# A two-layer attention and gated-MLP kernel without the 24 unread products of constants ahead of its first transposes

## The chip, the cores and the metric

The kernel runs on all 8 cores of one Trainium2 chip, each core on its own half of the queries of one sequence. There is no exchange between the cores. Times are device microseconds of the slowest core. The profile is one execution, read on its slowest core, core 4; cores 0 to 3 are one die and 4 to 7 the other.

## The reference, cut to what matters

Four sequences of 1024 tokens with 128 features go through two layers. In each the output of an attention block is multiplied by a SiLU gate from a feed-forward block and added to x.

```
x = L0_attn_x
xn = _layernorm(x, axis=-1)
s = _L0_attn_ref(xn, ...)            # _ln, 16 heads of 8: banded softmax attention + linear attention, then an MLP
g = _silu(_L0_ffn_ref(xn, ...))      # ternary weights, gelu, layernorm
x = x + s * g
xn = _layernorm(x, axis=-1)
s = _L1_attn_ref(xn, ...)            # 16 heads of 64, causal softmax attention
g = _silu(_L1_ffn_ref(xn, ...))      # 4-bit block quantisation of activations and weights
x = x + s * g
```

The change lies in the first microseconds, where layer 0 computes `xn`, its second normalisation `xa`, and `xa @ Wqkv_a`.

## The kernel before

The kernel is written engine by engine: one block each for SyncE, GpSimd, ScalarE, VectorE and TensorE, with instructions in an order fixed by hand and semaphores between them. A core holds one sequence as 8 tiles of 128 tokens (`T = 8`, two halves of `TQ = 4` tiles), with keys for all tokens and, in layer 1, queries for every second tile.

The front of the kernel, up to 24 us, runs like this:

- SyncE loads x in two halves (`x_in[0]`, `x_in[1]`), then, when the first half is in, constants and weights. ScalarE's queue loads the vectors, the identity (`ident`) and the weights of the banded projection (`qkva_in`).
- GpSimd sets its constants in one run of memsets: `spin` (128 x 256 bf16 ones), `mhalf`, `ones`, `neg`, three `spread` tiles, three `vaug` tiles (in the trace `work` and `linT`), `val`, `bmask` and `mex` (in the trace `probs`). Then it computes 1/sigma as a power (`st`, helper `rstd`) for each half of x.
- VectorE computes mean and variance of each tile (`stats`, `mv`), waits for GpSimd's `st`, and normalises into `xa`.
- TensorE multiplies `spin` by itself 24 times into bank 6 of PSUM, from the moment that `spin` is set and the first half of x is in (`turn(24, ...)`). Nothing reads these products. Bank 6 is next written by the first of the replicas. Then it transposes the 8 tiles of `xa` into banks 0 and 1 (L1547), 4 for each half.
- ScalarE and VectorE scale and shift the transposed halves into `xaT`. TensorE computes the four projections (two for queries, two for keys, 512 columns each, f32) into banks 2 to 5. Each f32 matmul shows as two instructions in the trace.
- ScalarE rounds each projection to `q_hi` or `k_hi`, VectorE takes the rest as `q_lo` or `k_lo`. TensorE spreads the heads with 32 products of 512 columns (`q_hi`, `q_lo`, `k_hi`, `k_lo` by `spread`, 16 replicas of two products), which ScalarE and VectorE copy to `qst` and `kst`.

From there on the banded attention runs as a ring of 32 units over PSUM, beside projections for the linear attention. Layer 1 begins at about 190 us. All matmuls go through the helper `mm`, so that they share the line L1531 in the trace; tiles tell them apart.

Of the kernel before, what the change touches and what calls it, by code (L numbers as in the profile page):

```python
# [24 lines left out]
BF16 = mybir.dt.bfloat16  # L25
# [7 lines left out]
P = 128  # L33
# [176 lines left out]
def program(nc, x, head_w, wv_t, wo_t, wtab, vtab, rtab, ctab, w_gate, w_up, w_down, out):  # L210


    with ExitStack() as ctx:
        def sb(name, shape, dt=F32):
            return ctx.enter_context(nc.sbuf_tensor(name, shape, dt))

        def sem(name):
            return ctx.enter_context(nc.semaphore(name))

        def sig(name, per_seq, before=0):  # L220
            return Signal(sem(name), per_seq, before)
# [56 lines left out]
        mex = probs[:, 4096:4608].rearrange("p (g c) -> p g c", g=4)  # L278
        wmax = sb("wmax", [P, 2, 4, 4])
        ident_r = sb("ident_r", [P, P], F32R)  # L280
        spin = sb("spin", [P, 2 * P], BF16)
        bmask = sb("bmask", [P, 2, P])
        poke = sb("poke", [P, 4])
        rdn = sb("rdn", [P, T, 4, 4])
# [25 lines left out]
        with ExitStack() as layer0:  # L310
# [16 lines left out]
            kaT, qf, kf, z0, z1, z2, z3, interT, ktok_, _ = (work[:, k * L:(k + 1) * L] for k in range(10))  # L327
# [45 lines left out]
        def bank(n):  # L373
            return pair[n // 2][:, n % 2, :]
# [12 lines left out]
        x_in = [sem(f"x_in{h}") for h in range(2)]  # L387
# [28 lines left out]
        feat_neg = sig("feat_neg", 4)  # L416
        feat_exp = sig("feat_exp", 4)
        feat = sig("features", 4)
        spin_set = sem("spin_set")
        spread_zero = sem("spread_zeroed")  # L420
        spread_set = sem("spread_set")
        aug_set = sem("vaug_set")
# [80 lines left out]
        def replica(r):  # L503

            half, g, k = r // 8, r % 8 // 2, r % 2
            return bank(REP_BANK[r % 8]), (qst, kst)[k][:, g, half * 512:(half + 1) * 512]
# [41 lines left out]
        def fp4_pieces(part):  # L548

            if part == 0:  # L550
                return [(v, m, v) for (v, _), m in zip(wstage, (gate[:, :, :].rearrange("p t c -> p (t c)"),
                                                               neg[:, 0:WN - T * C]))]
            src = (xnq if part == 1 else hh[:, 2 * part - 4:2 * part - 2, :]).rearrange("p t n -> p (t n)")
            size = src.shape[1]
            return [(fa[:, 0:size], fm[:, 0:size], src)]

        @block.sync
        def _(sp):
            for h in range(2):
                sp.dma_start(xs[:, half_tiles(h), :], x[TQ * P * h:TQ * P * (h + 1), :]  # L560
                             .rearrange("(t p) c -> p t c", p=P)).then_inc(x_in[h], 16)
            sp.wait_ge(x_in[0], 16)
            sp.dma_start(cst[:, P:C_N], ctab[:, P:C_N]).then_inc(cst_in, 16)
            sp.dma_start(wts[:, W_QKVS:W_PA], wtab[:, W_QKVS:W_PA]).then_inc(qkvs_in, 16)
            sp.dma_start(row[:, :], rtab.partition_broadcast(P)).then_inc(row_in, 16)
            sp.dma_start(wts[:, W_PA:W_N], wtab[:, W_PA:W_N]).then_inc(wts_in, 16)

            sp.wait_ge(xb_ready.sem, 1)
            fill_drained(sp, "xnT1")
            for k, w in enumerate((w_gate, w_up)):  # L570
                sp.dma_start(wnat[:, k, 0:2, :], w[0:2 * P, :].rearrange("(t p) c -> p t c", p=P)).then_inc(wstage_in, 16)
                sp.dma_start(wnat[0:FI - 2 * P, k, 2, :], w[2 * P:FI, :]).then_inc(wstage_in, 16)
            sp.dma_start(xn[:, 6:8, :].rearrange("p t c -> p (t c)"), w_down[:, 0:2 * P]).then_inc(wstage_in, 16)
            sp.dma_start(wdn_rest[:, :], w_down[:, 2 * P:FI]).then_inc(wstage_in, 16)
            sp.wait_ge(*lin_pv(0, T))
            sp.dma_start(hw[:, :, :, :], head_w).then_inc(hw_in, 16)
            sp.dma_start(wv[:, :], wv_t).then_inc(hw_in, 16)
            for k in range(2):
                sp.dma_start(wo[k * E1:(k + 1) * E1, :, :], wo_t[:, k * NPAIR:(k + 1) * NPAIR, :]).then_inc(hw_in, 16)

            sp.wait_ge(ready, 1)
            sp.dma_start(out.rearrange("(t p) c -> p t c", p=P), xdq).then_inc(stored.sem, 16)
            sp.wait_ge(*stored(0, 16))
# [1 line left out]

        @block.gpsimd
        def _(pool):
            pool.memset(spin[:, :], 1.0).then_inc(spin_set, 1)
            pool.memset(mhalf[:, :], -0.5).then_inc(pool_const, 1)
            pool.memset(ones[:, :], 1.0).then_inc(pool_const, 1)  # L590
            pool.memset(neg[:, :], NEG).then_inc(pool_const, 1)
# [20 lines left out]
            for b in range(NB):  # L612
# [133 lines left out]
                def fp4_result(part, dst):  # L746
                    for (v, m, _), at, d in zip(fp4_pieces(part), (0, T * C), dst):
                        ins = pool.tensor_tensor(fp4_blocks(d), fp4_blocks(v), fp4_factor(part, 0, at, v.shape[1]), ALU.mult)
                    ins.then_inc(fp4_done, 1)
# [344 lines left out]
        def _(dve):  # L1094
# [46 lines left out]
            def fp4_powers(link, part):  # L1141

                dve.wait_ge(fp4_scaled, part + 1)
                for v, m, _ in fp4_pieces(part):
                    link(dve.tensor_scalar(m.bitcast(I32), v.bitcast(I32), 0x7F800000, None, ALU.bitwise_and))
                for _, m, _ in fp4_pieces(part):
                    ins = dve.tensor_scalar(m, m, 1.0, FP4_ROUND, ALU.max, ALU.mult)
                ins.then_inc(fp4_power, 1)
# [380 lines left out]
        def _(pe):  # L1529
            def mm(o, lhsT, rhs, start=True, stop=True, **kw):  # L1530
                return pe.matmul(o, lhsT, rhs, start=start, stop=stop, **kw)  # L1531

            def turn(n, o, start=True):

                for _ in range(n):
                    mm(o, spin[:, 0:P], spin[:, 0:o.shape[1]], start=start, skip_group_check=True)

            pe.wait_ge(spin_set, 1)
            pe.wait_ge(x_in[0], 16)
            turn(24, bank(6)[:, 0:2 * P])  # L1540

            pe.wait_ge(ident_in, 16)
            for b in range(NB):
                for h in range(2):
# [10 lines left out]
                for r in range(16):  # L1555
                    half_, g, k = r // 8, r % 8 // 2, r % 2
                    m, _ = replica(r)
# [421 lines left out]
                def transposes(p, u):  # L1979
                    g, h = u // 2, u % 2  # L1980
                    m = take(("T", p, u))
                    pe.wait_ge(s_exp, (p * TQ + TQ - 1 - min(j for _, j in GROUPS[g])) * 2 + h + 1)
                    at = 0
                    for kb, j0 in GROUPS[g]:
                        for j in range(j0, TQ):
                            ins = pe.transpose(m[:, at:at + P], pb[p % 2][h][:, P_AT[j] + kb * P:P_AT[j] + (kb + 1) * P],  # L1986
                                               ident)
                            at += P
                    ins.then_inc(filled1, 1)
# [176 lines left out]
```

## Time and profile before

| | us |
|---|---|
| median of 3 runs | 426.05 (422.81 to 448.27) |
| profiled execution, slowest core | 425.42 |
| its span, core 4 | 423.6 |
| spans of the eight cores | 416.8 to 423.6 |
| TensorE busy in the span | 386.8 (91%) |
| VectorE busy | 248.2 (59%) |
| ScalarE busy | 201.0 (47%) |
| GpSimd busy | 101.8 (24%) |

A busy TensorE is not TensorE at its peak: a matmul that waits behind others in the pipeline counts as busy. The clock in the profile is what the chip granted, as a share of 2.4 GHz: 0.50 is 1.2 GHz. The core's span begins with its first instruction, so times of different cores are not on one axis.

### The profile page before, as it was taken

Reading aid. Unit: us, or ns where it says so; the run is one execution under the profiler, and the core shown is the slowest. Engines: PE = TensorE matmul, PEld = TensorE weight load, DVE = VectorE, ACT = ScalarE, POOL = GpSimd, SP = SyncE. Lnnn points to the kernel's source line nnn. Section 1 sums busy time; section 2 is a strip of 40 time slices with the busy share of each in tenths; the row PEclk is TensorE's granted clock in tenths of the full one; section 3 lists DMA queues with packets and bytes.
Section 4 is the critical chain, followed back from the end, with each engine's and each line's share of the span. In section 5 each row is a group of like instructions: output and inputs, shape, how many; then the busy total and the mean of one; then the engine's idle time right before and its main releaser. Section 6 shows DMA issues by size and latency. Waiting matters only on the chain.

```text
span 423.6 us, 7815 instructions; the slowest of 8 cores (416.8 to 423.6 us)
## 1 busy us (share of the span) xinstructions
PE 386.8 (91%) x3135; PEld 254.0 (60%) x3135; DVE 248.2 (59%) x510; ACT 201.0 (47%) x402; POOL 101.8 (24%) x137
## 2 busy tenths in 40 slices
PE   4998898997999999999898998997989899999985
PEld 3664555565665566996765645555564666556655
DVE  5765957656403666474757658667556545556533
ACT  2657534434355343426465373543645534645530
POOL 9749982230001230110471301405000000000000
PEclk9886868578588888899997899999999999999999
DMA  7300020000000000500000000000000000000000
GB/s 156 125 3 1 0 53 2 2 2 2 2 2 2 2 2 2 181 20 1 2 0 2 0 2 0 2 2 2 0 2 0 2 0 2 0 2 2 0 2 25
DMA packets 4131, 6.36 MB, mean 15 GB/s; under 512 B 576, under 2 KB 3328, under 8 KB 3840
## 3 DMA queue, kind: packets, MB, share of 16 engines
q1 hardware_dynamic: 3664, 5.60, 4.8%
q8 instruction: 25, 0.41, 0.4%
q10 hardware_dynamic: 432, 0.27, 0.4%
q14 instruction: 10, 0.08, 0.1%
HBM read 5.61 MB, written 0.26 MB: 14 GB/s over the span
## 4 chain that ended last, share of the span: by engine, by line
PE 57%; DVE 23%; issue 11%; ACT 6%; POOL 2%; DVEq 0%; POOLq 0%; ACTq 0%
PE pair L1531 49%; PE pair L1986 5%; DVE pair L1226 5%; DVE wmax L1227 4%; DVE nm L1403 3%; DVE pt L1418 2%; ACT probs L997 1%; DVE q_l L1397 1%; PE pair L1831 1%; ACT q_h L992 1%; DVE k_l L1393 1%; ACT pt L1006 1%; DVE probs L1239 1%; ACT pb_odd L997 1%; DVE qsc L1133 1%
## 5 line engine op out<-in xcount | busy, mean ns | idle before, releaser
L1403 DVE TENSOR_REDUCE nm<-pair 128x1 f32<-128x1024 f32 (+3 forms) x64 | 49.9, 818 | 22.4 <-PE pair L1531 22.4
L1531 PE MATMUL pair<-pt,vp 128*64 128x256 f32 (+3 forms) x256 | 41.5, 443 | 10.5 <-issue 6.1
L883 ACT ACTIVATE probs<-pair 128x1024 f32<-128x1024 f32 x28 | 28.7, 1025 | 43.3 <-PE pair L1531 43.3
L1418 DVE COPY pt<-pair 128x512 f32<-128x512 f32 x40 | 27.5, 688 | 25.0 <-PE pair L1986 24.4
L997 ACT ACTIVATE pb_odd<-pair,nm 128x1024 f32<-128x1024 f32 (+3 forms) x32 | 25.2, 794 | 29.3 <-DVE nm L1403 29.0
L997 ACT ACTIVATE probs<-pair,nm 128x1024 f32<-128x1024 f32 (+3 forms) x32 | 25.3, 794 | 24.2 <-DVE nm L1403 23.7
L1226 DVE COPY_PREDICATED pair<-cst,pair 128x512 f32<-128x512 int32 x28 | 19.3, 691 | 29.4 <-issue 29.4
L1277 DVE TENSOR_TENSOR probs<-pair,cst 128x1024 f32<-128x1024 f32 x16 | 18.8, 1218 | 27.9 <-PE pair L1531 27.9
L1006 ACT ACTIVATE pt<-pair 128x512 f32<-128x512 f32 x40 | 23.7, 592 | 23.0 <-PE pair L1986 23.0
L1531 PEld LDWEIGHTS pair<-pt,vp 128*64 128x64 f32 x256 | 15.3, 136 | 22.2 <-issue 17.3
L1531 PE MATMUL pair<-qmax,kst 32*128 32x128 f32 x240 | 25.9, 342 | 0.0
L1531 PE MATMUL pair<-k_h,q_h 64*128 64x512 f32 (+1 forms) x96 | 22.8, 436 | 1.9 <-ACT probs L997 1.2
L1531 PE MATMUL pair<-kst,qst 32*128 32x256 f32 (+1 forms) x128 | 19.5, 389 | 5.4 <-DVE tmp L1255 2.2
L1986 PEld LDWEIGHTS pair<-cst,probs 128*128 128x128 f32 x160 | 18.4, 145 | 9.8 <-issue 7.5
L1986 PE MATMUL pair<-cst,probs 128*128 128x128 f32 x160 | 23.4, 284 | 0.8 <-DVE k_l L1393 0.7
L1531 PE MATMUL pair<-band_b,ident_b 128*128 128x512 bf16 (+1 forms) x64 | 24.1, 468 | 0.0
L1986 PEld LDWEIGHTS pair<-cst,pb_odd 128*128 128x128 f32 x160 | 17.6, 140 | 9.8 <-issue 7.9
L1986 PE MATMUL pair<-cst,pb_odd 128*128 128x128 f32 x160 | 22.4, 278 | 1.1 <-DVE k_l L1393 1.1
L1531 PE MATMUL pair<-probs,work 128*32 128x128 f32 (+1 forms) x304 | 23.1, 420 | 0.0
L1531 PEld LDWEIGHTS pair<-kst,qst 32*128 32x128 f32 x128 | 12.5, 236 | 17.0 <-issue 11.0
L1227 DVE TENSOR_REDUCE wmax<-pair 128x4 f32<-128x512 f32 x32 | 22.1, 691 | 1.1
L1531 PEld LDWEIGHTS pair<-qmax,kst 32*128 32x128 f32 x240 | 20.8, 241 | 2.1 <-issue 2.1
(313 smaller groups left out, 794.7 us busy)
## 6 DMA issues: line engine op xcount, KB each, us to landing
wts<-wtab SPq DMA_DIRECT2D x1, 1216.0 KB, 10.7
hw<-head_w SPq DMA_DIRECT2D x1, 1024.0 KB, 5.8
xs<-x SPq DMA_DIRECT2D x2, 256.0 KB, 4.0
wv<-wv_t SPq DMA_DIRECT2D x1, 512.0 KB, 7.0
wo<-wo_t SPq DMA_DIRECT2D x2, 256.0 KB, 6.8
cst<-ctab SPq DMA_DIRECT2D x1, 459.0 KB, 4.5
row<-rtab SPq DMA_DIRECT2D x1, 256.0 KB, 8.3
out<-xa SPq DMA_DIRECT2D x1, 256.0 KB, 2.3
```

The source lines that it names most:

```text
L883: act.activation(p[:, :, :, :].rearrange("p a h q -> p (a h q)"), S.rearrange("p a h q -> p (a h q)"), ACT.Exp, scale=WIN_SCALE)\
L992: act.activation(q_h[i % 2][:, :], bank1(("q", i)), ACT.Copy, scale=L1_SCALE).then_inc(q_hi1, 1)
L997: act.activation(pb[i % 2][h][:, P_AT[j]:P_AT[j] + WIDTH[j]], scores_of(h, n), ACT.Exp, bias=nm1[:, i % 2, h, j:j + 1], accum_out=dn1[:, i ...
L1006: act.activation(pt[0][n % NPT][:, :], bank1(key), ACT.Copy).then_inc(bank_by_a, 1)
L1133: link(dve.tensor_reduce(qsc[:, 0, at:at + n], src.rearrange("p t (n q) -> p (t n) q", q=QB), X, ALU.max, apply_absolute_value=True))
L1226: link(dve.copy_predicated(S[:, :, P:2 * P], bcm(cst[:, C_JGT:C_JGT + P].bitcast(I32), 4), before))
L1227: dve.tensor_reduce(wmax[:, n % 2, i % 4, :], S[:, :, P:2 * P], X, ALU.max, negate=True)\
L1277: dve.tensor_tensor(am[2 * (n % 2) + k], flat(k).rearrange("p (h r) -> p h r", h=8), bcm(cst[:, C_KLE:C_KLE + P], 8), ALU.mult).then_inc(l ...
L1403: dve.tensor_reduce(nm1[:, i % 2, h, j:j + 1], scores_of(h, n), X, ALU.max, negate=True).then_inc(s_max, 1)
L1418: dve.tensor_copy(pt[1][n % NPT][:, :], bank1(key)).then_inc(bank_by_v, 1)
L1531: return pe.matmul(o, lhsT, rhs, start=start, stop=stop, **kw)
L1986: ins = pe.transpose(m[:, at:at + P], pb[p % 2][h][:, P_AT[j] + kb * P:P_AT[j] + (kb + 1) * P], ident)
```

## The change

The tile `spin`, its semaphore, its memset at the head of GpSimd's queue, the helper `turn`, TensorE's waits for `spin_set` and for the first half of x, and the 24 products are gone. All other instructions stand in the order in which they stood, on every engine. The transposes wait, as before, for the identity and for `xa`.

```diff
--- before.py
+++ after.py
@@ -278,7 +278,6 @@
         ident_r = sb("ident_r", [P, P], F32R)
-        spin = sb("spin", [P, 2 * P], BF16)
         bmask = sb("bmask", [P, 2, P])
@@ -416,7 +415,6 @@
         feat = sig("features", 4)
-        spin_set = sem("spin_set")
         spread_zero = sem("spread_zeroed")
@@ -585,7 +583,6 @@
         @block.gpsimd
         def _(pool):
-            pool.memset(spin[:, :], 1.0).then_inc(spin_set, 1)
             pool.memset(mhalf[:, :], -0.5).then_inc(pool_const, 1)
@@ -1529,15 +1526,6 @@
                 return pe.matmul(o, lhsT, rhs, start=start, stop=stop, **kw)
-
-            def turn(n, o, start=True):
-
-                for _ in range(n):
-                    mm(o, spin[:, 0:P], spin[:, 0:o.shape[1]], start=start, skip_group_check=True)
-
-            pe.wait_ge(spin_set, 1)
-            pe.wait_ge(x_in[0], 16)
-            turn(24, bank(6)[:, 0:2 * P])
 
             pe.wait_ge(ident_in, 16)
```

## Rows read from the trace of the kernel before

**Rows 1.** The list of cores: span and mean granted clock.

```profile
core 0: 416.8 us, clock 0.912
core 4: 423.6 us, clock 0.894
die 1 (median of its cores): 420.1 us, clock 0.903
```

**Rows 2.** The chain that ended last, core 4: start us, us, what.

```profile
0.72 0.31 POOL spin L588
...
6.58 0.43 POOL probs L598
...
7.10 1.04 POOL st L606
...
8.17 2.15 DVE xa L1123 x8
...
11.09 9.16 PE pair L1531 x28
```

**Rows 3.** Timeline of TensorE on core 4: start us, us, what [idle before].

```profile
3.98 4.07 PE L1531 MATMUL pair<-spin 128*128 128x256 bf16 x24 [3.98 <-DMA xs<-x]
9.43 0.63 PE L1547 MATMUL pair<-cst,xa 128*128 128x128 f32 x4 [1.38 <-DVE xa L1123]
10.37 0.66 PE L1547 MATMUL pair<-cst,xa 128*128 128x128 f32 x4 [0.31 <-DVE xa L1123]
11.09 3.91 PE L1531 MATMUL pair<-xaT,wts 128*128 128x512 f32 x8
14.34 0.92 PE L1531 MATMUL pair<-q_hi,spread 128*128 128x512 f32 x1
15.09 0.43 PE L1531 MATMUL pair<-q_lo,spread 128*128 128x512 f32 x1
15.35 0.43 PE L1531 MATMUL pair<-k_hi,spread 128*128 128x512 f32 x1
```

**Rows 4.** Windows of core 4, instructions with `spin` alone; TensorE's matmuls stand first.

```profile
5.00:6.00 1.00, 1.00 (x6) 0.73 (x5) 0.00 (x0) 1.00 0.39 97
7.00:8.00 1.00, 1.00 (x10) 0.69 (x8) 0.00 (x0) 1.00 1.08 295
```

**Rows 5.** Timeline of TensorE on core 2, then on core 5: the products of constants.

```profile
4.33 4.74 PE L1531 MATMUL pair<-spin 128*128 128x256 bf16 x24 [4.33 <-DMA xs<-x]
...
4.23 5.28 PE L1531 MATMUL pair<-spin 128*128 128x256 bf16 x24 [4.23 <-DMA xs<-x]
```

**Rows 6.** Timeline of TensorE on core 4: clock 0.81 at 29, 0.50 at 34 and 60.

```profile
29.33 1.22 PE L1531 MATMUL pair<-xaT,wts 128*128 128x512 f32 x2
...
34.80 2.07 PE L1531 MATMUL pair<-xaT,wts 128*128 128x512 f32 x2 [1.81 <-ACT work L856]
...
60.09 1.06 PE L1531 MATMUL pair<-cst,probs 128*128 128x128 f32 x4
```

**Rows 7.** Windows of core 4, all; the granted clock is third from last.

```profile
13.00:14.00 1.00, 1.00 (x4) 0.48 (x3) 0.89 (x2) 0.70 (x2) 1.00 (x2) 0.92 1.02 409
14.00:15.00 1.00, 1.00 (x3) 0.40 (x2) 0.84 (x2) 0.67 (x1) 1.00 (x3) 0.81 0.87 370
```

**Rows 8.** Timeline of TensorE on core 6: replica products at full clock.

```profile
15.06 0.40 PE L1531 MATMUL pair<-k_hi,spread 128*128 128x512 f32 x1
15.29 0.39 PE L1531 MATMUL pair<-k_lo,spread 128*128 128x512 f32 x1
```

**Rows 9.** Windows from 60 to 120, core 0 and core 4; then core 4 near 76.

```profile
60.00:120.00 60.00, 55.36 (x723) 34.80 (x719) 31.95 (x83) 27.25 (x35) 11.24 (x10) 0.79 0.03 6
...
60.00:120.00 60.00, 56.01 (x647) 35.26 (x645) 32.44 (x84) 25.55 (x33) 11.67 (x10) 0.70 0.04 7
...
76.00:77.00 1.00, 1.00 (x10) 0.50 0.00 0
```

## The prediction

> **What bounds the kernel now.** Begin with the list of cores: the time is that of the slowest, and core 4's span is 423.6 us against core 0's 416.8, at a mean granted clock of 0.894 against 0.912 [rows 1]. The profiled execution took 425.42 us, so 1.8 us lie outside the span. The three runs shown have their median at 426.05 us and their lowest at 422.81, so the sum below is made against 425.42 and compared with a median that is 0.15% above it.
>
> Next the chain that ended last, at its front end on core 4 [rows 2]. Its first link that matters is GpSimd: the memset of `spin`, then the other memsets down to `probs` without a gap long enough to matter, then the power for the first 1/sigma at 7.10, which releases VectorE's normalisation at 8.17. That releases the transposes (9.43 and 10.37), and these the projections at 11.09. TensorE is in the chain from there until beyond 20 us. The 24 products of constants aren't in it. They lie ahead of it on TensorE, from 3.98 to 8.05, and TensorE then idles for 1.38 us until VectorE's `xa` is there [rows 3]. So removing them frees no time on the path of core 4. What they can be worth is what they do to TensorE's clock.
>
> That is in the third view, the count of those products in each microsecond [rows 4]. Products of 256 columns start 5 or 6 to a microsecond until 6 and 10 to a microsecond from 7 on: the first are at about 1.2 GHz (256 columns in 0.213 us), the last at 2.4 (0.107 us). The column of the granted clock stands at 1.00 through all of it, so here the column can't be used, and the pace must be. Had all 24 been fast they would take 2.57 us, had all been slow 5.12. The 4.07 us of core 4 [rows 3] are 14 slow and 10 fast ones, so its clock rose some 3.0 us after TensorE's first work. The same sum for core 2 (4.74 us) gives 4.4 us, and core 5 (5.28 us) had none that was fast [rows 5]. So the rise came 3.0 to some 5.3 us after the first work, in an unlucky case later than the last product. It was up when the transposes began: a group of four takes 0.63 or 0.66 us [rows 3], and in the lists of the seven other cores the same groups take 0.60 to 0.66.
>
> **The change, part by part.**
>
> *The memset of `spin` and its semaphore.* The chain has it from 0.72 for 0.31 us, with the other memsets behind it [rows 2]. Neighbouring memsets overlap by some hundredths, so I take 0.25 us for it. GpSimd's queue is full up to the power at 7.10, so on core 4 the power, `xa` and the first transpose move 0.25 us forward, from 9.43 to 9.18. On a core whose x arrives late the stats end later than this and it gains nothing. Term: -0.25 us. It is contained in the starting time used below.
>
> *24 matmuls and their 24 weight loads, and TensorE's two waits ahead of them.* Their own time is off the path of core 4: zero, covered by the wait for `xa`. That cover is 1.38 us; without it the time of the products would count. On core 5 they end within the modelled ends just as the transposes begin, so there too no more than a tenth or two can come back. Bank 6, which they write, is written again only by a replica, so no wait hangs on it.
>
> *The clock.* Now the first work of TensorE is the first transpose at 9.18, and it starts at 1.2 GHz.
> Four transposes at a granted 0.50 take 1.06 us [rows 6] against 0.63 [rows 3]: the first group ends at 10.24. The second group's `xa` is there at 10.12, so it starts at once and ends at 11.30 or so. The projections start at 11.36 against 11.09: +0.27 us with the gain of GpSimd inside.
> From there TensorE has the path to itself (four projections back to back in 3.25 us to the first replica, then 32 products of 512 columns, 0.26 us from start to start [rows 3]). While it is at 1.2 GHz it does half the work of 2.4 GHz, so the delay is half the time between 11.36 and the rise. The rows at the low level agree: a 512-column f32 projection takes 2.07 us at 0.50 and 1.22 at 0.81 [rows 6].
> When does it rise? No row shows TensorE starting cold with transposes. The nearest are the products' own delays, 3.0 to 5.3 us after first work, which from 9.18 gives 12.2 to 14.5: delays of 0.4 to 1.6 us. Their middle, some 4 us (as on cores 2 and 4 on average), gives 13.2 and 0.9 us. The other reading counts from the projections at 11.36, as the transposes have gaps between them and the products had none: 14.4 to 16.7, delays of 1.5 to 2.7 us. I take the first reading with its upper half, since the slowest of eight cores counts and the transposes are the lighter start: a delay of 1.3 us. Term: 0.27 + 1.3 = +1.6 us, with ends at +0.7 and +2.9.
>
> *The fall to 0.81.* The granted clock of core 4 falls to 0.81 in the microsecond after 13 [rows 7], while the replica products of core 6 still start 0.23 to 0.24 us apart beyond 15 [rows 8]. At 0.81 they start 0.262 us apart [rows 3]. If the fall moves back with the work by 1.5 us, six or so replicas run 0.03 us faster: -0.2 us. If it doesn't move, nothing. I take -0.2.
> The Trainium skill ("TensorE: Matmul & The Clock Gate", Part 1, the warning on the peak-current limiter) says that a die goes to 13/16 within about 5 to 20 us of its third core starting dense matmuls, and that all-ones operands don't trip it. The trace doesn't bear out both halves: core 4's fall comes under 3 us behind its first real projection and 10 us behind its first product of ones. If the ones do count, their removal puts the fall off by the 5.2 us between 3.98 and 9.18, which would give back up to 0.6 us instead of 0.2; by the rule as it stands, 0.2.
>
> *What is next.* Nothing after 24 us waits for a transfer of the front, and the waits of GpSimd there are for ScalarE, which follows TensorE. I find no slack that would swallow a microsecond, so the delay is carried to the end.
>
> Sum: 425.42 + 1.6 - 0.2 = **426.8 us**, 0.3% more. A measurement of this kernel can tell about 2% (8.5 us), so the forecast is "no difference that can be told".
>
> **The rivals.**
>
> 1. *The rise is counted from the projections.* For it: the gaps in the transposes (9.43 to 11.03 holds 1.29 us of work). Against: a product in the queue is also only work. +1.8 to +2.9 us less 0.2: 427.0 to 428.1, middle 427.6.
>
> 2. *TensorE stays at 1.2 GHz through the replicas and into the ring.* This is the one that ends slower than the margin. Its place is 11.4 to some 35 us. Price: the four projections take about 0.86 us each at full clock (3.25 us for them all with the first replica pulled ahead a little) and twice that at 1.2 GHz, so the first replica starts at 11.36 + 6.9 = 18.2 instead of 14.34: +3.9 us. Then 32 products at 0.425 instead of 0.262 us (0.81 against 0.50): +5.2. Each microsecond of full work at 0.50 after that costs another 0.38; three of them make +1.1. 425.42 + 10.2 = 435.6 us, or +2.2%. It passes 2% only if the rise is still out when the last replica is done, over 20 us after the first work. For it: core 4 stands at 0.50 in dense work near 76 us [rows 9]. Against: the products show a rise within about 5.5 us on all eight cores.
>
> 3. *The delay is lost on the way.* If the ends of the front are loosely coupled (ScalarE's and VectorE's parts of the split lie between projections and replicas), a slower projection hides some of it, and GpSimd's 0.25 us is all that is left: 425.2 to 425.8.
>
> 4. *The low stretches fall otherwise.* From 60 to 120 core 4 has a mean of 0.70, core 0 of 0.79 [rows 9], and that is most of the 6.8 us between them. Where TensorE's idle spots (one of 1.81 us ends at 34.80, and the clock is at 0.50 after it [rows 6]) fall against the clock's decisions is not under control, and a shift of 1.5 us draws it again. If the slowest core then has a stretch less, it ends like the median of its die: 420.1 + 1.8 + 1.4 = 423.3, and at best 421.5. If it has another one, worth some 3 us, 430. This is as likely one way as the other.
>
> **How the numbers follow.** Forecast 0.40; rival 1 0.20; rival 2 0.05; rival 3 0.12; rival 4 downwards 0.11, upwards 0.10; the remaining 0.02 is a gain of over 2%, for which I know no mechanism. The likeliest case gives 426.8. The forecast's own range is 425.9 to 427.3. With rivals 1, 3 and most of 4 inside, 8 in 10 lie between 421.8 and 430.5. Slower by over 2% is rival 2 and a sliver of rival 4: 0.06. Faster by over 2%: 0.02. Within: 0.92.
>
> **What would show it.** GpSimd's power starts at about 6.85 and the first transpose near 9.2 on cores where x is early. The first group of transposes takes about 1.0 us instead of 0.63. The first one or two projections start 1.7 us apart, the last ones 0.86. The first replica starts at about 15.7 instead of 14.34, and the last one ends about 1.4 us later. The fall to 0.81 comes later by a microsecond or two. A first replica at 14.1 to 14.5 would refute the clock step, one beyond 18 would be rival 2, and one at 16.5 rival 1. If the front is right and the end isn't, the low stretches between 33 and 120 us decided.

## The result, and the profile after

| | us |
|---|---|
| before, median of 20 runs | 425.38 (420.34 to 448.27) |
| after, median of 20 runs | 421.56 (410.21 to 449.45) |
| ratio after/before | 0.973, 95% interval 0.969 to 0.976 |
| profiled execution after | 427.29 |

The medians are over all runs; the ratio is of the runs in which both dies ended alike, and those of the changed kernel lie at 410.2 to 413.6 us. By it the kernel is 2.7% faster, where 0.3% slower was forecast. The median over all runs is only 0.9% lower: in 12 of the 21 executions whose cores are listed some cores were held back, and these took 421 us or more. The profiled execution is one of the twelve. Two of its cores ran slower than the rest, and that pair is what the case turns on. The list of cores of the changed kernel, to be read beside [rows 1]:

```profile
core 0: 411.9 us, clock 0.958
core 1: 406.8 us, clock 0.966
core 2: 410.7 us, clock 0.950
core 3: 407.9 us, clock 0.966
core 4: 410.5 us, clock 0.958
core 5: 406.9 us, clock 0.966
core 6: 419.1 us, clock 0.906
core 7: 425.5 us, clock 0.896
```

Before, every core had a mean granted clock of 0.894 to 0.912. Now six have 0.950 to 0.966 and span 407 to 412 us, and cores 6 and 7 look like the cores of before. Core 3 serves for the comparison, as its die is undisturbed. Its front, TensorE's timeline after, then before (columns as in [rows 3]):

```profile
9.20 2.05 PE L1535 MATMUL pair<-cst,xa 128*128 128x128 f32 x8 [9.20 <-DVE xa L1120]
11.31 5.49 PE L1528 MATMUL pair<-xaT,wts 128*128 128x512 f32 x8
16.23 0.79 PE L1528 MATMUL pair<-q_hi,spread 128*128 128x512 f32 x1
16.86 0.40 PE L1528 MATMUL pair<-q_lo,spread 128*128 128x512 f32 x1
```

```profile
11.11 3.67 PE L1531 MATMUL pair<-xaT,wts 128*128 128x512 f32 x8
14.22 0.80 PE L1531 MATMUL pair<-q_hi,spread 128*128 128x512 f32 x1
14.85 0.40 PE L1531 MATMUL pair<-q_lo,spread 128*128 128x512 f32 x1
```

The projections take 5.49 instead of 3.67 us and the first replica starts 2.0 us later. The front is slower, as forecast. The rest is faster. Windows of core 3 after, then before: the granted clock is third from last.

```profile
0.00:24.00 24.00, 14.74 (x48) 9.60 (x48) 14.50 (x45) 10.23 (x18) 17.62 (x35) 1.00 0.54 124
60.00:120.00 60.00, 53.55 (x771) 33.51 (x763) 31.97 (x83) 29.44 (x38) 11.14 (x10) 0.92 0.03 6
120.00:176.00 56.00, 53.98 (x702) 39.35 (x702) 39.24 (x101) 24.19 (x61) 10.71 (x9) 1.00 0.12 39
```

```profile
0.00:24.00 24.00, 18.78 (x78) 13.24 (x79) 16.13 (x48) 10.67 (x18) 17.84 (x36) 0.94 0.55 124
60.00:120.00 60.00, 55.41 (x710) 35.10 (x712) 32.09 (x84) 27.69 (x36) 10.63 (x9) 0.78 0.02 6
120.00:176.00 56.00, 56.00 (x682) 36.99 (x674) 30.35 (x73) 24.46 (x60) 9.06 (x8) 0.81 0.12 31
```

On core 3 the clock no longer falls to 0.81. Where the time comes from can be dated by ScalarE's landmarks on the same core, by line, after and then before: the eight gelus, the first drains of the tail, and layer 1's exponentials.

```profile
L904 ACT ACTIVATE big<-pair x8: 597/598/599, 124.9 to 153.2; 128x512 f32<-128x512 f32 x8
L920 ACT ACTIVATE num<-pair x2: 592/599/606, 157.5 to 158.0; 128x512 f32<-128x512 f32 x2
L994 ACT ACTIVATE probs<-pair,nm x32: 471/794/1117, 203.4 to 359.8; 128x1024 f32<-128x1024 f32 x8, 128x768 f32<-128x768 f32 x8, 128x512 f32<-128x512 f32 x8, 128x256 f32<-128x256 f32 x8
```

```profile
L907 ACT ACTIVATE big<-pair x8: 597/597/598, 131.0 to 163.4; 128x512 f32<-128x512 f32 x8
L923 ACT ACTIVATE num<-pair x2: 593/600/607, 168.4 to 168.9; 128x512 f32<-128x512 f32 x2
L997 ACT ACTIVATE probs<-pair,nm x32: 467/796/1119, 214.8 to 370.5; 128x1024 f32<-128x1024 f32 x8, 128x768 f32<-128x768 f32 x8, 128x512 f32<-128x512 f32 x8, 128x256 f32<-128x256 f32 x8
```

The changed kernel is 2.0 us behind at the first replica, 6.1 ahead at the first gelu, 10.9 ahead at the tail, 11.4 at the first exponential of layer 1 and 10.7 at the last. All of the gain lies in the stretch in which the kernel before ran at 0.81, and none behind it.

How long is that stretch? Core 6 fell in both kernels. Its windows around the fall and the return, after:

```profile
17.00:18.00 1.00, 1.00 (x6) 0.81 (x5) 1.00 (x3) 0.65 (x2) 0.94 (x4) 0.92 0.00 0
18.00:19.00 1.00, 1.00 (x6) 0.83 (x4) 0.90 (x2) 0.55 (x2) 0.39 (x7) 0.81 0.00 0
177.00:178.00 1.00, 1.00 (x10) 1.00 (x9) 0.93 (x6) 0.55 (x2) 0.00 (x0) 0.81 0.00 0
178.00:179.00 1.00, 1.00 (x11) 0.98 (x9) 0.97 (x6) 0.63 (x2) 0.36 (x1) 0.95 0.00 0
```

and before:

```profile
16.00:17.00 1.00, 1.00 (x5) 0.84 (x4) 1.00 (x3) 0.60 (x1) 1.00 (x2) 0.83 0.00 0
175.00:176.00 1.00, 1.00 (x10) 1.00 (x9) 0.00 (x0) 0.00 (x0) 0.00 (x0) 0.81 0.95 381
176.00:177.00 1.00, 1.00 (x10) 1.00 (x9) 0.78 (x2) 0.00 (x0) 0.00 (x0) 0.91 1.00 389
```

From the share of each window at 0.81 the fall is at 17.6 and the return at 178.3 after, 16.1 and 176.5 before: 160.7 and 160.4 us. The other seven cores of the kernel before give 160.4 to 163.3, and the fallen cores in the traces of e3, e6 and e13 below 159.3 to 161.0. In all of these one fall lasts about 160 us. So the question isn't how much work runs near the fall, but whether the fall happens.

### The profile page after: what moved, and what is told of

Read it like the earlier page. It is cut to its first block, busy times and chain, and to the rows that moved or that the text cites. A ratio compares the mean times of both kernels' runs of the same rounds, so it can differ in the third digit from the quotient of the medians.

```text
span 425.5 us, 7765 instructions; the slowest of 8 cores (406.8 to 425.5 us)
## 1 busy us (share of the span) xinstructions
PE 385.1 (91%) x3111; PEld 252.2 (59%) x3111; DVE 248.1 (58%) x510; ACT 200.9 (47%) x402; POOL 101.6 (24%) x136
## 4 chain that ended last, share of the span: by engine, by line
PE 57%; DVE 23%; issue 11%; ACT 6%; POOL 2%; DVEq 0%; POOLq 0%; ACTq 0%
PE pair L1528 49%; PE pair L1974 5%; DVE pair L1223 5%; DVE wmax L1224 4%; DVE nm L1400 3%; DVE pt L1415 2%; ACT probs L994 1%; DVE q_l L1394 1%; PE pair L1819 1%; ACT q_h L989 1%; DVE k_l L1390 1%; ACT pt L1003 1%; DVE probs L1236 1%; ACT pb_odd L994 1%; DVE qsc L1130 1%
## 5 line engine op out<-in xcount | busy, mean ns | idle before, releaser
L1974 PEld LDWEIGHTS pair<-cst,pb_odd 128*128 128x128 f32 x160 | 17.6, 141 | 9.8 <-issue 7.9
```

## The experiments

Each run lists all eight cores. The cores fall in pairs (0 and 1, 2 and 3, 4 and 5, 6 and 7), 0.1 to 0.3 us apart. A pair is counted as fallen when both its cores have a mean clock below 0.93; a core that never falls to 0.81 for long mostly has 0.94 to 0.99, as every core has stretches at 0.50. The count doesn't say when a pair fell; only the traces do. Chips differ in how easily they fall, so each count stands against the kernel before on the same chip:

| chip | kernel | pairs fallen | median us |
|---|---|---|---|
| first | changed | 17 of 84 | 421.56 |
| B | before | 11 of 44 | 420.43 |
| B | e1 waits and memset, no products | 0 of 24 | 413.32 |
| B | e2 load at 23 us | 0 of 24 | 415.26 |
| B | e3 products of zeros | 14 of 32 | 425.08 |
| B | e4 changed, projections twice | 4 of 32 | 421.11 |
| C | before | 37 of 44 | 425.22 |
| C | e5 changed | 2 of 28 | 413.20 |
| C | e6 load at 14.5 us | 17 of 28 | 425.07 |
| C | e8 projections spaced | 0 of 24 | 415.57 |
| C | e10 changed, load twice | 4 of 24 | 418.17 |
| D | before | 27 of 44 | 421.29 |
| D | e11 projections in two pairs | 0 of 28 | 419.80 |
| D | e9 load at 18.5 us | 0 of 24 | 411.69 |
| D | e2b load at 23 us | 2 of 24 | 410.62 |
| D | e4b changed, projections twice | 8 of 24 | 425.19 |
| E | before | 59 of 68 | 424.17 |
| E | e12 changed | 2 of 24 | 413.17 |
| E | e13 load at 18.5 us | 33 of 52 | 424.03 |
| E | e14 changed, load at 21 us | 1 of 24 | 413.06 |
| F | before | 2 of 116 | 411.68 |
| F | e15 projections in two pairs | 0 of 48 | 412.43 |
| F | e17 changed, two pairs | 0 of 48 | 414.48 |
| F | e18 changed | 0 of 48 | 413.19 |

For the kernel before on the first chip the cores of each run aren't known, but its 20 times are all above 420 us, and in its profile all four pairs had fallen.

The theories: **A**, the four f32 projections, with no pause between them (the dense burst), bring the fall when they run at full clock, and without the products the burst runs mostly at 1.2 GHz; **B**, transfers beside full-rate work bring it; **C**, the products' own current counts.

**e1**, against the kernel before:

```diff
-            turn(24, bank(6)[:, 0:2 * P])
```

> The kernel before with the memset of the constants, its semaphore and both waits of TensorE in place, and only the 24 products left out. In the trace of the changed kernel six of eight cores never fell to 0.81; before, all eight did, at 13.4 to 16.1 us, and stayed there for 160 to 163 us. If the products decide that (every theory below), this runs like the changed kernel: some 411 to 414 us where no pair of cores falls, 420 to 425 where one does, and most pairs don't fall. If the memset's 0.25 us or the waits decided it, all pairs fall and the time is about 425.

No pair fell, 412.2 to 413.6 us in all six runs; in the kernel before on this chip 8 of 11 runs had a fallen pair. The memset and the waits don't matter, the products do.

**e3**:

```diff
-            pool.memset(spin[:, :], 1.0).then_inc(spin_set, 1)
+            pool.memset(spin[:, :], 0.0).then_inc(spin_set, 1)
```

> The kernel before with 0.0 instead of 1.0 as the constant of the 24 unread products. Theory C, the products' own current counts towards the fall: zeros draw less, so fewer pairs fall, and the time lies between the two kernels, 412 to 424 us. Theories A and B, the products only bring the clock up early: the rise comes as before, all pairs fall at 13 to 16 us, 424 to 426 us. If zeros didn't raise the clock at all, the transposes would take 1.0 us for four and the rest would run like the changed kernel; that would leave C open.

TensorE's timeline on its core 0: the zeros take as long as the ones and the transposes are at full pace.

```profile
4.50 5.25 PE L1531 MATMUL pair<-spin 128*128 128x256 bf16 x24 [4.50 <-DMA xs<-x]
9.58 0.61 PE L1547 MATMUL pair<-cst,xa 128*128 128x128 f32 x4
```

Zeros raise the clock like ones, and pairs fall at least as often (14 of 32 against 11 of 44). Theory C is out, as far as the values in the products go. That the products act only through the clock behind them is the simplest reading, but it is argued, as no run raised the clock by other means.

**e2 and e2b** (theory B), **e6** and **e9/e13** differ only in what the load waits for:

```diff
+            sp.wait_ge(rep_full, 16)      # e2, e2b; e6: proj_full, 4; e9, e13: rep_full, 8
             sp.dma_start(wts[:, W_PA:W_N], wtab[:, W_PA:W_N]).then_inc(wts_in, 16)
```

> The kernel before, products included, but the 1216 KB load of weights is issued only when the last replica is done (about 23 us) instead of at 5 us, so that little is transferred while the projections run. Theory A, the dense f32 projections at full clock make the die's clock fall: it falls as before, all or nearly all pairs at 13 to 16 us, time 424 to 428. Theory B, transfers together with full-rate work make it fall: most pairs keep 1.00, time 410 to 416. In either case the late load may cost the stage at 32 us up to 3 us.

> The kernel before with its products, the 1216 KB load only after the last replica, once more beside the kernel before on this chip: on a chip where the kernel before fell in 11 of 44 pairs it had 0 of 24. Theory A alone: it falls about as often as the kernel before here. A sum of both (projections and transfers each add): it falls, but clearly less often. Theory B alone: no falls, 412.4 us.

> The kernel before with its products, the 1216 KB load issued when the fourth projection is done (about 14.5 us), so that it runs beside the replicas instead of beside the projections. Theory B in its wide form (transfers beside any full-rate work): pairs fall as before, at 17 to 22 us, 420 us or more. Theory B in its narrow form (transfers beside dense f32 projections): no pair falls, 409.5 to 412 us, which would beat both kernels. Theory A (projections alone): falls as before at 13 to 16 us.

> The kernel before with its products, the 1216 KB load issued after the eighth replica (about 18.5 us). Transfers then rest from 12 to 19 us. The same with the load at 14.5 us still fell in 17 of 28 pairs, with the load at 23 us in none of 24, but on another chip. Theory A: falls at 13 to 17 us in most pairs where the kernel before has them, time as before. Theory B (transfers): few falls, 410 to 412 us.

> The kernel before with its products, the 1216 KB load issued after the eighth replica: 0 of 24 pairs had fallen. If the fall needs the burst of projections and transfers together, none falls again, and it takes 410.5 to 412.5 us: 2 to 2.5 us less than the changed kernel where neither falls, since its projections run at full clock. If the load's place doesn't matter, it falls as often as the kernel before.

On chips B and D moving the load did nearly all that the removed products did (0 of 24, 0 of 24, 2 of 24), which looked like theory B. The three longest runs of e2, at 418 to 423 us, each have one lone slow core and no fallen pair. Chip E says otherwise: 33 of 52 fell. Windows of e13's core 4, the last column is GB/s:

```profile
12.00:13.00 1.00, 1.00 (x4) 0.50 (x3) 0.06 (x1) 0.69 (x1) 1.00 (x2) 1.00 0.00 0
13.00:14.00 1.00, 1.00 (x4) 0.45 (x3) 0.89 (x2) 0.75 (x2) 1.00 (x2) 1.00 0.00 0
14.00:15.00 1.00, 1.00 (x4) 0.55 (x3) 0.89 (x2) 0.83 (x2) 1.00 (x3) 1.00 0.00 0
15.00:16.00 1.00, 1.00 (x5) 0.82 (x5) 0.89 (x2) 0.97 (x2) 1.00 (x2) 0.92 0.00 0
16.00:17.00 1.00, 1.00 (x5) 0.83 (x4) 1.00 (x3) 0.60 (x1) 1.00 (x2) 0.81 0.00 0
```

Nothing has been transferred since 12 us and nothing is until 20, and the clock falls at 15.6, where it fell before. Transfers aren't needed. They seem to add something, by very different amounts: 0.63 of the pairs fell instead of 0.87 on chip E, 0 and 0.08 instead of 0.61 on chip D. In e6 the load began at 15 us, just ahead of the falls at 15.4 to 16.4, and 17 of 28 fell.

**e10**: the changed kernel with the load made twice.

```diff
             sp.dma_start(wts[:, W_PA:W_N], wtab[:, W_PA:W_N]).then_inc(wts_in, 16)
+            sp.wait_ge(wts_in, 16)
+            sp.dma_start(wts[:, W_PA:W_N], wtab[:, W_PA:W_N]).then_inc(wts_in, 16)
```

> The changed kernel, but the 1216 KB load is made twice, one behind the other, so that transfers last until about 21 us, beside the replicas at full clock (weights used only when the second is in). Theory B in its wide form: more pairs fall than in the changed kernel, at 18 to 22 us. Theory A, and theory B in its narrow form: no more than in the changed kernel, 411 to 415 us.

On core 1 transfers ran at 399 and 409 GB/s beside the replicas at full clock, and the clock kept 1.00:

```profile
19.00:20.00 1.00, 1.00 (x6) 0.82 (x5) 1.00 (x2) 0.67 (x2) 0.24 (x4) 1.00 0.96 399
20.00:21.00 1.00, 1.00 (x6) 0.79 (x5) 1.00 (x2) 0.67 (x2) 0.00 (x0) 1.00 0.99 409
```

4 of 24 against 2 of 28: too few to tell. Theory B in its wide form isn't borne out.

**e4 and e4b** (theory A): the changed kernel, the four projections once more behind themselves, unread.

```diff
+                for n in range(4):
+                    k, at = n % 2, slice(n // 2 * 512, (n // 2 + 1) * 512)
+                    mm(bank(6 + k), wts[:, W_QKVA + k * C:W_QKVA + (k + 1) * C], xaT[:, at])
```

> The changed kernel with the four projections computed a second time, into banks 6 and 7, where nothing reads them; by then the clock is up. Theory A (dense f32 projections at full clock make it fall): nearly all pairs fall, at about 18 to 21 us, and the time is 424 to 430 us. Theory B (transfers together with full-rate work): the loads are over by 16 us, so pairs fall no more often than in the changed kernel, one in five, and the time without a fall is 413 to 417 us (3.4 us more for the extra work).

> The changed kernel with the four projections computed twice, once more: it had 4 of 32 pairs fallen on a chip where the kernel before had 11 of 44 and the changed kernel without products 0 of 24. Theory A: on a chip where the kernel before falls in most pairs this falls in at least a third of them, at 18 to 21 us, against one in ten to one in five of the changed kernel. Theory B: no more than the changed kernel.

4 of 32 and 8 of 24. That is less than the "nearly all" expected, and meets the "at least a third" only on chip D, just. It is also less than the kernel before had on the same chips (38 of 88 together), although the repeated burst runs at full clock. So such a burst isn't enough to bring the fall each time. The changed kernel alone wasn't run on these two chips; e1, which lacks only the products, had 0 of 24 on chip B. This supports A without showing it.

**e8** (theory A from the other side): warm, but each projection waits.

```diff
                     pe.wait_ge((xat_by_a, xat_by_v)[n // 2], 1)
+                    if n:
+                        pe.wait_ge(split_hi, n)
```

> The kernel before with its products and loads, but each projection after the first waits until ScalarE has rounded the one ahead of it (some 0.8 us of idle TensorE behind each). Theory A (dense projections at full clock): the pairs fall less often or not at all, 411 to 414 us. Theory B (transfers beside full-rate work of any kind): the replicas still meet the tail of the loads, so pairs fall about as often as before, 420 us or more in most runs. The spacing costs 2 to 3 us by itself.

TensorE on its core 2:

```profile
11.08 1.10 PE L1531 MATMUL pair<-xaT,wts 128*128 128x512 f32 x2
13.04 1.10 PE L1531 MATMUL pair<-xaT,wts 128*128 128x512 f32 x2 [0.87 <-ACT q_hi L821]
15.01 1.10 PE L1531 MATMUL pair<-xaT,wts 128*128 128x512 f32 x2 [0.87 <-ACT k_hi L821]
16.98 1.10 PE L1531 MATMUL pair<-xaT,wts 128*128 128x512 f32 x2 [0.87 <-ACT q_hi L821]
17.51 0.79 PE L1531 MATMUL pair<-q_hi,spread 128*128 128x512 f32 x1
```

With all products, all loads and the same projections, 0 of 24 against 37 of 44 on the same chip. The clock isn't the same on every core, though. Six cores of this trace keep the pace of core 2; on cores 1 and 6 the granted clock drops to 0.50 during the third projection and stays there until 22 us. Core 6:

```profile
15.02 1.67 PE L1531 MATMUL pair<-xaT,wts 128*128 128x512 f32 x2 [0.87 <-ACT k_hi L821]
17.55 2.04 PE L1531 MATMUL pair<-xaT,wts 128*128 128x512 f32 x2 [0.87 <-ACT q_hi L821]
```

So on six cores the pauses alone are the difference; on two a lower clock comes with them. e8 costs 3.3 us at the front on core 2 (first replica 17.51 against 14.19) and is still 2.2% faster than before (0.978, 0.973 to 0.983).

**e11 and e15**: warm, with replicas 0 to 3 between the second and the third projection.

```diff
-                for n in range(4):
+                def projection(n):
...
+                projection(0)
+                projection(1)
...
                 for r in range(16):
+                    if r == 4:
+                        projection(2)
+                        projection(3)
...
+                    if r in (2, 3):
+                        pe.wait_ge((xat_by_a, xat_by_v)[r - 2], 1)
```

> The kernel before with its products and loads, but replicas 0 to 3 (8 products of 512 columns) stand between the second and the third projection, so that the dense f32 projections come in two bursts of 1.7 us instead of one of 3.3. Theory A (the burst of projections at full clock): pairs fall clearly less often than in the kernel before on the same chip, and where none falls it takes 410 to 412 us, about 1 us for the gap; with few falls it is the fastest of all kernels here. If two bursts do as much as one, pairs fall as before and the time is 421 to 426 us.

> The kernel before with its products, replicas 0 to 3 between the second and third projection, once more: 0 of 28 pairs had fallen where the kernel before had 27 of 44. Theory A (the burst of f32 projections at full clock): none or nearly none fall again, and runs in which no core has a long stretch at 0.50 take 411.5 to 413 us, within 1 us of the changed kernel. If the 0 of 28 was that chip's, it falls like the kernel before, 420 to 425 us.

0 of 28 against 27 of 44. The split brings a pause with it: TensorE idles 0.80 us for `q_lo` ahead of the first replica. So e11 doesn't tell a pause from lighter work in between. Its median of 419.8 isn't a fall of a pair: in five of seven runs one or two single cores took about 418 us or more. In the profiled one core 0 kept 1.2 GHz from 102 to beyond 130 us under full work:

```profile
102.00:104.00 2.00, 2.00 (x22) 1.07 (x14) 0.89 (x3) 0.04 (x1) 0.00 (x0) 0.50 0.04 8
110.00:130.00 20.00, 20.00 (x170) 11.41 (x173) 0.00 (x0) 7.72 (x10) 0.00 (x0) 0.50 0.00 1
```

The kernel before and e2 have such cores too (416.2 us in two runs of the kernel before on chip B). On chip F, where even the kernel before hardly falls, e15 had none of them, so it proves nothing about falls, only that the split costs little: 412.43 against 411.68 (1.002, 1.000 to 1.005).

**e5, e12 and e18**, the changed kernel itself, **e14** with the load moved behind the eighth replica (the edit of e9), **e17** with the two pairs of e11:

> The changed kernel once more, beside the kernel before on the same chip, since chips differ in how often a pair of cores falls to 0.81. Where no core falls it should take 411 to 414 us, 2 to 3 us more than the kernel before where none falls (409.8 and 410.9 in two of eleven runs). Pairs fallen: fewer than in the kernel before, at most one in five.

> The changed kernel, beside the version that looks best so far, on one chip. About one pair in ten falls; 412.8 to 413.3 us where none does.

> The changed kernel beside these two on one chip, for a direct comparison: about one pair in ten falls, 412.8 to 413.3 us in the runs without.

> The changed kernel with the 1216 KB load after the eighth replica (about 21 us). If projections and transfers add up, no pair falls here: 412.8 to 415 us in every run, with up to 2 us for a load that is now late for the stage at 32 us. If the falls left over in the changed kernel have another cause, one pair in ten still falls.

> The changed kernel with the replicas 0 to 3 between the second and third projection. Theory A: the changed kernel's left-over falls (about one pair in ten) go as well, and every run takes 412.5 to 415 us. If what the changed kernel's falls have in common is something else, one pair in ten still falls.

e5's trace holds a surprise. Its pair 0/1 is the one that fell, but not at the front: there both cores keep 1.00. Core 0, in windows of 1 us:

```profile
163.00:164.00 1.00, 1.00 (x11) 1.00 (x11) 0.93 (x8) 0.00 (x0) 0.00 (x0) 0.99 0.82 156
164.00:165.00 1.00, 1.00 (x10) 1.00 (x9) 0.97 (x3) 0.60 (x1) 0.00 (x0) 0.81 1.05 344
323.00:324.00 1.00, 1.00 (x10) 0.59 (x8) 0.83 (x2) 0.10 (x1) 0.00 (x0) 0.83 0.00 0
```

The fall comes at 163.9 us, during back-to-back 128x128 products in the tail of layer 0, and the return at 323.9, again 160 us later. So a fall isn't tied to the projections of the front. What brings it there, and how many of the falls that the changed kernel has left are of this kind, no run shows.

On chips C and E the changed kernel takes 0.973 (0.967 to 0.979) and 0.976 (0.970 to 0.981) of the time before, with 2 of 28 and 2 of 24 pairs fallen. On chip F, where 2 of 116 pairs fell in the kernel before, it is *slower*: 1.0049 (1.0024 to 1.0074), or 2.0 us (1.5 between the medians), and none of its pairs fell, where e18 expected one in ten. e14's 1 of 24 against 2 of 24 can't be told apart. e17 had no falls but nor had anything else there, and 414.5 us makes it the slowest of the four.

No version beats both kernels everywhere. On chip F e15 is 0.8 us better than the changed kernel and 0.8 worse than the one before; on chips that fall, splitting or spacing the burst had no fall in 52 pairs where the kernel before had 64 in 88, but the split's lone cores at 1.2 GHz cost it the median there.

## Why the prediction was wrong, and where it was right

- **That removing the products frees no time on the path** held, and so did the front's times: power at 6.86 (6.85 forecast), first transpose at 9.20 (9.18), projections at 11.31 (11.36). GpSimd's row on core 3:

```profile
6.86 3.69 POOL L603 TENSOR_TENSOR st<-st,mhalf 128x4 f32<-128x4 f32 x3
```

- **The price of the cold start** was +1.6 us with ends at 0.7 and 2.9. The first replica starts at 14.93 to 16.63 on the eight cores, 16.23 on core 3, where 15.7 was forecast; some 2.0 us against core 3 of before, and 2.0 us at the end on chip F. The truth lies between the forecast and the first rival, which counted the rise from the projections. Core 4, for which 15.7 was worked out, had 16.56, the first rival's sign, though its first transpose came late (9.64).
- **The step that failed is the one on the fall to 0.81.** It asked only when the fall comes: "if the fall moves back with the work by 1.5 us ... -0.2 us. If it doesn't move, nothing." That the fall might not come at all was no case, neither in the sum nor among the rivals. Where it does come it moved as said, from 16.1 to 17.6 us on core 6. Where it doesn't, the term was -0.2 and measured some -13 on core 3: 10.7 us of lead at the last exponential and the 2.0 lost at the front. A gain of over 2% had been given a chance of 0.02, with no mechanism.
- The row was there to ask the question. All eight cores fell within 2.3 to 5 us of the first projection, all came back some 160 us after, and the later, equally busy layer 1 ran mostly at 1.00. A state that begins once and ends by itself is a switch; the prediction treated it as the weather. The rows can't say what turns it: e5's fall at 163.9 us comes elsewhere, and there much of layer 1 runs at 0.81.
- **The rule of the skill.** The prediction set the Trainium skill ("TensorE: Matmul & The Clock Gate", Part 1, peak-current limiter) against the trace by the place of the fall alone. The same passage says that the limiter is driven by current and depends on the data. That a start with pauses avoids the fall (e8, e11) fits this, though no run measured a current. The passage speaks of the whole die; here cores 6 and 7 fell while 4 and 5 of their die kept 1.00. Its case that all-ones operands don't trip it is open here, since the products are over before the fall; zeros did as ones (e3).
- **The rivals.** "The low stretches fall otherwise" had the right place, that the clock decides the end, but its best case was 421.5 us, as it reckoned with one stretch at 0.50 and not with 160 us at 0.81. Part of the 13 us may still be its own: up to 200 us core 3 stands at 0.50 in 18 windows of 1 us, and in 22 before the change, which is worth up to 2 us (an estimate, half of the 4 us). The second rival is out, as no core stayed cold through the replicas.
- On chip F, where hardly any pair falls in either kernel, the direction and size would have held: +0.3% forecast, +0.5% measured. The forecast was made from a trace in which all cores fell, so that would have been luck.

What is shown: the gain is the missing fall, and the products bring it (e1), whatever values they hold (e3). Transfers aren't needed for it (e13). With the products in place, pauses in the burst or a split of it removed the falls on chips C and D (e8, e11: none in 52 pairs).

What is argued: that the products act by having the burst run at full clock, and that the changed kernel rarely falls because its projections run at 1.2 GHz for most of their time. The changed kernel's trace fits this. On core 3 the four projections take 4.9 us to the first replica instead of 3.1, so some 3.6 us of them are at 1.2 GHz. Core 6, of the pair that fell, had the earliest rise of all eight, and only some 1.1 us at 1.2 GHz (estimates, twice the delay against 3.1 us):

```profile
11.29 4.21 PE L1528 MATMUL pair<-xaT,wts 128*128 128x512 f32 x8
14.93 0.79 PE L1528 MATMUL pair<-q_hi,spread 128*128 128x512 f32 x1
```

It isn't proof: core 7, which fell with core 6, was among the late ones (16.49), in e12 two cores with a first replica at 15.10 and 15.25 kept 1.00, and no run held the clock down by another means. Not tested: whether it matters that all eight cores run the burst at nearly the same moment.

Open: what brings a fall elsewhere, as in e5, what makes a chip fall easily, what share transfers have, and the runs of about 440 us and more, in both kernels, in which some pairs had a mean clock near 0.80 over the whole run. One fall takes the mean from some 0.96 to 0.905, so several falls one behind the other would give that; this is an estimate, and no trace shows such a run.

## What to carry to other kernels

Before costing a change, ask of each lasting drop of the granted clock whether it is a switch: date its begin and end on every core, and look for the work just ahead of it. Warming TensorE up saved 2 us here, and on chips that fall easily it brought a fall that cost some 13 us in the next 160. A pause within the dense burst ahead of a fall is a cheap thing to try. And such a gain belongs to the chip that it is measured on: have the unchanged kernel run beside the new one, and look at each core's clock in every run.

## What the runs showed of the hardware that wasn't expected

- A long fall to 0.81 comes to pairs of cores (0/1, 2/3, 4/5, 6/7). In the six traces with one (before, after, e3, e5, e6, e13) it lasts 159.3 to 163.3 us, wherever it begins.
- There are short ones too: on chip F pairs in the traces of e15, e17 and e18 stand at 0.81 for 4 to 15 us between 180 and 199 us. They are too short to show in the counts above.
- The likelihood of a long fall differs by chip: the same kernel had 2 of 116 pairs fallen on one and 59 of 68 on another.
- The column of the granted clock stands at 1.00 from the start of each trace, though TensorE's pace there is that of 1.2 GHz: 5 to 6 products of 256 columns to a microsecond [rows 4], and 2.05 us for eight transposes that take 0.63 for four when warm.
- A single core can stay at 1.2 GHz for over 27 us of full work (e11, core 0) while its neighbours run at 2.4; its span is 418.0 us against 404.3 to 410.8 for the other seven.
